# Attention with a modulated second layer: the second layer's product one step later, and another order of scores, V and AV

## The edit

Layer 1 of pair p-2 is now computed in step p, into `B`, in two halves behind the first and the second score round. V of p is computed in one piece at the end of step p, behind Q of p+1, into `A`. Half of K comes between the second and the third round, and the third round is followed by both AV products of p-1, which go to `A[:, 1]` and `B[:, 1]`. K lies in `A[:, 0:1]` and `att[:, 3]`, Q in `att[:, 1:3]`. On VectorE each half of the demodulation stands between maxima. `take_p` of the second batch now comes behind the load of `vrow`, which waits for V. On GpSimd the second `scale_y` comes behind the whole normalization of the second batch.

```diff
@@ banks
+        def k_columns(c):
+            return columns(A, c) if c < 2 else att[:, 3, 256 * (c - 2):256 * (c - 2) + 256]
+        def q_columns(c):
+            return columns(att[:, 1:3], c)
+        def av_bank(p, b):
+            if p.k >= PAIRS - 2:
+                return att[:, b, :]
+            return B[:, 1, :] if b else A[:, 1, :]
+        def v_bank(p, b):
+            return (A if 1 < p.k < PAIRS - 1 else B)[:, b, :]
@@ sync, step
-                    sp.wait_ge(v_kept, p.count(2, 2))
-                    load_vrow(p.at(1))
...
+                sp.wait_ge(v_kept, p.count(2, 2))
+                load_vrow(p.at(1))
                 take_p(p, 1)
@@ gpsimd, step
-                if ahead:
-                    normalize(p, 1, range(0, 1))
-                if back and ahead:
-                    scale_y(p.at(-1), 1)
-                normalize(p, 1, range(1 if ahead else 0, NC))
-                if not ahead:
+                normalize(p, 1, range(NC))
+                if back:
                     scale_y(p.at(-1), 1)
@@ scalar, step
-                if back:
-                    keep_yx_hi(p.at(-1), 1)
                 if ahead:
                     keep_q_hi(p.at(1), 0)
                     keep_q_hi(p.at(1), 1)
+                if back:
+                    keep_yx_hi(p.at(-1), 1)
@@ vector, step
                 keep_scores(p, 0)
                 row_max(p, 0, 0, 6)
+                if p.k == 2:
+                    dve.wait_ge(dn_newton, 4)
+                if p.k > 1:
+                    demodulate(p.at(-2), B, range(0, 1))
                 keep_scores(p, 1)
                 row_max(p, 0, 6, H)
+                row_max(p, 1, 0, 8)
+                if p.k > 1:
+                    demodulate(p.at(-2), B, range(1, 2))
+                else:
+                    keep_v(p, 0)
+                    keep_v(p, 1)
                 keep_scores(p, 2)
-                row_max(p, 1, 0, H)
...
+                row_max(p, 1, 8, H)
+                keep_aT_lo(p.at(-1), 0)
                 invert_sum(p, 0)
+                keep_aT_lo(p.at(-1), 1)
+                first_residual(p.at(-1), 0)
+                transpose_blocks(p, 0)
+                first_residual(p.at(-1), 1)
+                invert_sum(p, 1)
+                keep_k_lo(p.at(1))
+                keep_q_lo(p.at(1), 0)
+                transpose_blocks(p, 1)
+                keep_q_lo(p.at(1), 1)
+                keep_yx_lo(p.at(-1), 0)
+                keep_yx_lo(p.at(-1), 1)
+                if p.k > 1:
+                    keep_v(p, 0)
                     keep_v(p, 1)
@@ tensor, step
+                ready_for_scores(p)
+                score_round(p, 0)
+                if back and p.k > 1:
+                    modulated(p.at(-2), B, chunks=range(0, 2))
+                else:
+                    for _ in early_v.pop():
+                        pass
+                score_round(p, 1)
+                if p.k > 1:
+                    modulated(p.at(-2), B, chunks=range(2, NC))
+                project_k(p.at(1), 0)
+                score_round(p, 2)
+                attend(p.at(-1), 0)
+                if p.k > 1:
+                    pe.wait_ge(out_done, p.at(-2).count(2, 2))
+                else:
+                    pe.wait_ge(v_kept, p.count(2, 2))
+                attend(p.at(-1), 1)
                 pe.wait_ge(s_kept, p.count(8, 8))
+                project_k(p.at(1), 1)
...
                 for b in range(2):
-                    pe.wait_ge(v_kept, p.count(2, b + 1))
-                    if back:
-                        project_out(p.at(-1), b)
-                if ahead:
-                    project_q(p.at(1), back)
-                    pe.wait_ge(klo_done, p.at(1).count(1, 1))
-                if not back:
-                    pe.wait_ge(dn_step, 1)
-                if back and p.at(1).k < LAST.k:
-                    modulated(p.at(-1), A)
+                    project_out(p.at(-1), b)
+                project_q(p.at(1), back)
+                if p.k > 1:
+                    pe.wait_ge(klo_half, p.at(1).count(1, 1))
+                    for _ in project_v(p):
+                        pass
```

More of the change, by code:

```diff
@@ L167, in build @@
         floor_done = sem("floor_done")
-        klo_done, qlo_done = sem("klo_done"), sem("qlo_done")
+        klo_half, klo_done, qlo_done = sem("klo_half"), sem("klo_done"), sem("qlo_done")
         rowmax_done, max_done = sem("rowmax_done"), sem("max_done")
@@ L430, in keep_q_hi @@
                 for c in range(2 * half, 2 * half + 2):
-                    last = nc.scalar.activation(qc_hi[:, c, :], columns(B, c), ACT.Identity, bias=qbias[:, c:c + 1])
+                    last = nc.scalar.activation(qc_hi[:, c, :], q_columns(c), ACT.Identity, bias=qbias[:, c:c + 1])
                 last.then_inc(qhi_done, 1)
@@ L438, in keep_k_hi @@
                     nc.scalar.activation(k_hi[:, c, :, 0:P],
-                                         columns(A, c).rearrange("p (b t) -> p b t", b=2), ACT.Identity,
+                                         k_columns(c).rearrange("p (b t) -> p b t", b=2), ACT.Identity,
                                          bias=kbias[:, c:c + 1])
@@ L542, in keep_aT_hi @@
                 for c in range(NC):
-                    last = nc.scalar.activation(aT_hi[:, b, c, :], att[:, b, P * c:P * c + P], ACT.Identity,
+                    last = nc.scalar.activation(aT_hi[:, b, c, :], av_bank(p, b)[:, P * c:P * c + P], ACT.Identity,
                                                 bias=vimgT[:, p.batch() + b, c:c + 1])
@@ L574, in splits_low, with keep_k_lo @@
                 return nc.vector.tensor_tensor(out_ap, in_ap, hi_ap.bitcast(F32), ALU.subtract)
-            def keep_k_lo(p):
+            def keep_k_lo(p, halves=range(NC)):
                 dve.wait_ge(khi_done, p.count(1, 1))
-                for c in range(NC):
-                    nc.vector.scalar_tensor_tensor(
-                        out=k_lo[:, c, :, 0:P], in0=columns(A, c).rearrange("p (b t) -> p b t", b=2),
+                for c in halves:
+                    last = nc.vector.scalar_tensor_tensor(
+                        out=k_lo[:, c, :, 0:P], in0=k_columns(c).rearrange("p (b t) -> p b t", b=2),
                         scalar=kbias[:, c:c + 1], in1=k_hi[:, c, :, 0:P].bitcast(F32), op0=ALU.add, op1=ALU.subtract)
+                    if c == 1:
+                        last.then_inc(klo_half, 1)
+                if halves[-1] < NC - 1:
+                    return
                 nc.vector.tensor_tensor(
@@ L592, in keep_q_lo @@
                     last = nc.vector.scalar_tensor_tensor(
-                        out=qc_lo[:, c, :], in0=columns(B, c), scalar=qbias[:, c:c + 1],
+                        out=qc_lo[:, c, :], in0=q_columns(c), scalar=qbias[:, c:c + 1],
                         in1=qc_hi[:, c, :].bitcast(F32), op0=ALU.add, op1=ALU.subtract)
@@ L600, in keep_v @@
                 dve.wait_ge(v_done, p.count(2, b + 1))
-                nc.vector.tensor_tensor(v[:, p.slot, b, :], B[:, b, :], vrow[:, b, :], ALU.add).then_inc(v_kept, 1)
+                nc.vector.tensor_tensor(v[:, p.slot, b, :], v_bank(p, b), vrow[:, b, :], ALU.add).then_inc(v_kept, 1)
             def keep_scores(p, r):
@@ L679, in keep_aT_lo @@
                     last = nc.vector.scalar_tensor_tensor(
-                        out=aT_lo[:, b, c, :], in0=att[:, b, P * c:P * c + P],
+                        out=aT_lo[:, b, c, :], in0=av_bank(p, b)[:, P * c:P * c + P],
                         scalar=vimgT[:, p.batch() + b, c:c + 1], in1=aT_hi[:, b, c, :].bitcast(F32),
@@ L756, in step @@
                     return first_step(p)
+                if not ahead:
+                    keep_scores(p, 0)
+                    row_max(p, 0, 0, 6)
+                    keep_scores(p, 1)
+                    row_max(p, 0, 6, H)
+                    keep_scores(p, 2)
+                    row_max(p, 1, 0, H)
+                    return last_step(p)
                 keep_scores(p, 0)
                 row_max(p, 0, 0, 6)
+                if p.k == 2:
+                    dve.wait_ge(dn_newton, 4)
@@ L759, in step @@
+                if p.k > 1:
+                    demodulate(p.at(-2), B, range(0, 1))
                 keep_scores(p, 1)
                 row_max(p, 0, 6, H)
-                keep_scores(p, 2)
-                row_max(p, 1, 0, H)
-                if not ahead:
-                    return last_step(p)
-                keep_v(p, 0)
-                if back:
-                    keep_aT_lo(p.at(-1), 0)
-                invert_sum(p, 0)
-                if back:
-                    keep_v(p, 1)
-                    keep_aT_lo(p.at(-1), 1)
-                    first_residual(p.at(-1), 0)
@@ L773, in step @@
[L773 to L778, removed]
-                if ahead:
[L780 to L790, removed]
+                row_max(p, 1, 0, 8)
[4 more added lines that the diff above has]
+                    keep_v(p, 1)
+                keep_scores(p, 2)
```

(80 more changed lines are left out.)

## The computation

```python
q, k, v = split(x @ w_qkv + b)                    # per token
k = concat([k_img, k]); v = concat([v_img, v])    # 129 keys
scores = where(causal, q @ k.T / sqrt(32), -10000) + mask
attn = softmax(scores) @ v
x1 = x + attn @ c_proj_w + c_proj_b               # layer 0
w = scale * weight * y;  w = w * rsqrt(sum(w * w) + 1e-8)
out = x1 + (w @ x1.reshape(in_f, img)).reshape(...)   # layer 1, modulated
```

## The kernel as it stood

| What | us |
|---|---|
| time, median of 3 (2226.19 to 2226.69) | 2226.29 |
| the profiled execution | 2226.85 |
| its span in the trace | 2225.0 |
| busy PE / DVE / ACT / POOL, whole span | 2201.1 / 1893.7 / 1283.8 / 1059.7 |
| one step, from score start to score start (1086.02 to 1119.97) | 33.95 |
| busy in that step: PE / DVE / ACT / POOL | 33.95 / 29.35 / 19.72 / 16.41 |
| start to start of plain products: 256 columns / 512 columns / scores | 0.12 / 0.23 / 0.11 |
| negated maxima of the first batch start (1094.56), exponentials start (1094.77), end of the second batch's (about 1109.15) | |
| aT_hi of the first batch (start 1099.42) | 1.10 |

### Profiler output for the unedited kernel

How to read it: one execution, slowest core, us unless ns; L and a number is a source line. 1 busy time by engine, 2 the same in 40 slices (tenths; PEclk the granted TensorE clock), 3 DMA queues, 4 the chain that set the end, 5 groups by cost and what they waited for, 6 DMA issues and landing times.

```text
span 2225.0 us, 60738 instructions
## 1 busy us (share of the span) xinstructions
PE 2201.1 (99%) x22636; PEld 1974.8 (89%) x22636; DVE 1893.7 (85%) x6738; ACT 1283.8 (58%) x5404; POOL 1059.7 (48%) x849
## 2 busy tenths in 40 slices
PE   7999999999999999999999999999999999999998
PEld 7898898988989988989889899889898998898887
DVE  6888888888888888888888888888888888888886
ACT  6465565565664655655656646556556466465563
POOL 3454544544534545445445345454354453554543
PEclk9999999999999999999999999999999999999999
DMA  5766666666667667566666676675666766766653
GB/s 210 208 181 189 200 177 195 202 186 195 189 180 204 182 187 203 176 195 202 186 195 191 178 207 179 189 202 174 195 201 184 198 189 180 204 181 187 202 168 95
DMA packets 165815, 419.71 MB, mean 189 GB/s; under 512 B 15632, under 2 KB 32784, under 8 KB 149008
## 3 DMA queue, kind: packets, MB, share of 16 engines
q1 hardware_dynamic: 165520, 415.83, 64.3%
HBM read 249.83 MB, written 165.94 MB: 187 GB/s over the span
## 4 chain that ended last, share of the span: by engine, by line
PE 94%; DVE 2%; DMA 2%; issue 1%; SPq 0%; POOL 0%; ACT 0%; POOLq 0%; DVEq 0%
PE B L876 16%; PE A L833 11%; PE B L835 11%; PE B L833 11%; PE B L834 11%; PE A L835 10%; PE A L834 10%; PE att L900 9%; PE att L916 5%; DMA p_blocks<-pB 1%; DMA pT<-p_blocks 1%; DVE S L615 0%; DVE S L625 0%; DVE pB L643 0%; DMA S<-in_wqkv 0%
## 5 line engine op out<-in xcount | busy, mean ns | idle before, releaser
L448 ACT ACTIVATE S<-S,nmax 128x129 f32<-128x129 f32 x2048 | 795.7, 405 | 792.0 <-DVE nmax L632 792.0
L365 POOL TENSOR_TENSOR S<-S,rz 128x512 f32<-128x512 f32 x512 | 555.5, 1110 | 1098.3 <-DVE rz L636 1098.3
L625 DVE CUSTOM_DVE_ANT_0 S<-S,maskb 128x129 f32<-128x129 f32 x2048 | 453.4, 287 | 18.6
L448 ACT ACTIVATION_READ_ACCUMULATOR S<-S,nmax 128x1 f32 x2048 | 415.0, 203 | 0.0
L615 DVE TENSOR_TENSOR S<-att,causal_scale 128x1032 f32<-128x1032 f32 (+2 forms) x256 | 308.8, 1226 | 13.2 <-PE att L900 5.9
L833 PE MATMUL A<-xT_hi,w_hi 128*128 128x256 f32 x1024 | 293.3, 286 | 0.3 <-DVE w_lo L574 0.2
L643 DVE STREAM_TRANSPOSE pB<-S 128x2048 f32<-128x2048 f32 x126 | 289.9, 2301 | 2.0 <-POOL S L365 2.0
L833 PE MATMUL B<-xT_hi,w_hi 128*128 128x256 f32 x1024 | 286.2, 280 | 2.3 <-DVE v L601 2.3
L835 PE MATMUL B<-xT_hi,w_lo 128*128 128x256 f32 x1024 | 286.4, 280 | 0.0
L834 PE MATMUL A<-xT_lo,w_hi 128*128 128x256 f32 x1024 | 286.0, 279 | 0.0
L835 PE MATMUL A<-xT_hi,w_lo 128*128 128x256 f32 x1024 | 285.9, 279 | 0.0
(11 more groups left out here) (102 smaller groups left out, 5274.4 us busy)
## 6 DMA issues: line engine op xcount, KB each, us to landing
p_blocks<-pB SPq DMA_DIRECT2D x126, 1024.0 KB, 4.9
pT<-p_blocks SPq DMA_DIRECT2D x504, 256.0 KB, 5.2
xT<-in_xt SPq DMA_DIRECT2D x64, 512.0 KB, 4.9
xin<-in_x SPq DMA_DIRECT2D x64, 512.0 KB, 6.1
vrow<-v_rows SPq DMA_DIRECT2D x64, 512.0 KB, 4.0
out<-xb SPq DMA_DIRECT2D x63, 512.0 KB, 6.7
maskb<-in_mask SPq DMA_DIRECT2D x64, 128.0 KB, 6.8
S<-in_wqkv SPq DMA_DIRECT2D x4, 512.0 KB, 8.0
```

Of the source, the lines that this page charges most:

```text
L365: nc.gpsimd.tensor_tensor(s, s, rz[:, b, heads].unsqueeze(2).to_broadcast([P, HC, P]), ALU.mult).then_inc(norm_done, 1)
L448: last = nc.scalar.activation(S[b][:, h, :], S[b][:, h, :], ACT.Exp, bias=nmax[:, b, h:h + 1], accum_out=zsum[:, b, h:h + 1])
L625: last = nc.vector.tensor_tensor_reduce(out=S[b][:, h, :], in0=S[b][:, h, :], in1=maskb[:, p.slot, b, :], scale=1.0, scalar=LOWEST, op0=AL ...
```

## Forecast, written ahead of the run

TensorE was taken to bound the 33.95 us step; an array change saves 0.2 to 0.3 us, waits take about half, so 0.16 us per step remain, 10 us in all: 2216 us, range 2206 to 2231.

## Timing with the edit

New time over old: 1.0098, so slower.

The changed kernel takes 2247.40 us (median of 4, 2246.72 to 2249.03), the kernel before 2226.24 us on the same chip. The ratio of the times is 1.0098, with a 95% interval of 1.0083 to 1.0113: about 21 us slower. The spans differ by as much, 2244.9 against 2225.0 us, at a granted clock of 0.998 and 0.996, so the clock is no part of it.

The account below looks back on a forecast made before the run.

Parts of the forecast that it names:

- TensorE bounds the kernel: Steady step: TensorE is busy for the whole 33.95 us between score starts; only fewer TensorE cycles, without added waits, shorten it.
- One change of array shape goes: Third score round directly ahead of AV: one exit and one entry go, saving 0.2 to 0.3 us a step, 12 to 18 us.
- aT_lo comes 0.1 to 0.3 us after TensorE wants it: First batch, ahead of the output projection: aT_lo arrives late, and waits take about half the saving, leaving 0.16 us per step.
- The half demodulation ahead of the first maxima delays them: On VectorE, 1.1 us of demodulation now precedes the first maxima; exponentials, aT_hi and aT_lo follow from them.
- The second circle: From scores through maxima, exponentials, normalization, block transpose, q_lo, yx_lo and V to next scores: about 33.8 us, VectorE just keeps up.
- DMAs have 3 us of room: The loads were expected to have 3 us to spare in the changed order.
- The way to the other side: VectorE's new order closes a circle of 34.2 us through aT_lo, and the kernel takes 2240 us; chance of slower 0.15.

## Review

### Why the prediction was wrong

The main cause: the change put VectorE on the path that closes each step. The demodulation, 2.1 us, moved from the border of two steps into VectorE's work between the first score copy and aT_lo (the low part of the attention output, which the output projection needs), and one maximum there is held 0.31 us by GpSimd's xT_lo, which the late V pushed beside it; in return a copy of V, 0.6 us, left this stretch. VectorE works 15.80 us without a wait, aT_lo ends at 17.16 us behind the score start (15.70 before), and TensorE waits 0.51 us a step for VectorE, where the array change that went saves only 0.18. The net is 0.31 us in 59 steps, 18 of the 21 us. With three quarters of the demodulation left out the step fell to 33.72 us and the kernel to 2219.55 us, under the 2226.5 us of the kernel before. With the demodulation whole and the held maximum set free, by splitting xT_lo by batch and starting it behind yx_lo, the step was 33.96 us and the kernel took 2228.17 us.

Point by point:

- *TensorE bounds the kernel, and only fewer of its cycles or an added wait can move the time.* Right for the kernel before; both terms were the right ones to weigh.
- *One change of array shape goes, worth 0.2 to 0.3 us a step, 12 to 18 us in all.* Right in kind, measured just under the low end: V and layer 1 went from 11.83 to 11.65 us. From scores straight into AV took 0.21 us, the upper end of what was estimated for it. That is 11 us over 59 steps. The Trainium skill, "TensorEngine Tiling (Array Packing)", section "Key Properties", says that a change of tiling mode drains TensorE; the 0.21 us between scores and AV, both tiled but in different shapes, where 0.11 is plain, agrees with a cost at such a change, though no row shows the draining itself.
- *aT_lo comes 0.1 to 0.3 us after TensorE wants it, and such waits take half of the saving, so that 0.16 us a step remain.* This is the step that failed, by its size. The wait for aT_lo by itself, 0.25 us, lies in the stated 0.1 to 0.3. But by then TensorE had already lost 0.16 us, most of it to the third copy of scores, and the projection's second product started 0.10 us late; neither was a term. Waits came to 0.51 us a step, more than the whole saving and not half of it. The sum also took the durations of VectorE's operations from a trace in which GpSimd was elsewhere at that time. That xT_lo would now run beside the first maximum, and hold it 0.31 us in each step, was in no term. Without this hold the waits were still as large as the saving: the kernel with xT_lo split and timed has a step of 33.96 us, where 33.95 was the kernel before.
- *The half demodulation ahead of the first maxima delays them, and exponentials and aT_hi carry the delay to aT_lo.* Only half of the way was right. aT_hi was ready 0.19 us before VectorE came to aT_lo; what aT_lo waited for was VectorE's own queue. The other path was close behind: with aT_lo put ahead of the last eight maxima VectorE waited 0.36 us for aT_hi. Moving that half behind the maxima of the first batch started the exponentials 0.43 us earlier and made the kernel slower (2278.82 us), as VectorE then stood idle 0.51 us for the second score round.
- *The second circle (scores, second batch's exponentials and normalization, block transpose, low parts, V, next scores) sums to about 33.8 us.* Not contradicted: VectorE was idle for 0.48 us ahead of the first copy of scores in the changed kernel, so this circle was not the one that closed.
- *DMAs have 3 us of room.* Nearly right. Issuing the last load of pT ahead of the load of vrow left the median step at 34.27 us. A few steps were up to 0.8 us longer for late pT, as one was in the kernel before; what makes the DMA late in just those steps stays open.
- *The way to the other side: VectorE's order closes a circle of 34.2 us through aT_lo.* This is what happened, at 34.26. It was priced at 2240 us, and slower had a chance of 0.15; the hold by GpSimd wasn't part of it, and with the hold set free the step was 33.96 us, so the nearness of 34.2 to 34.26 is in part luck. Both cases rested on the same few tenths, and a rest of 0.16 us from terms of 0.3 and 0.1 to 0.3, each known to 0.1 at best, didn't carry a chance of 0.60 for faster.

### What to carry to other kernels

Where one engine is full and the others look 15% free, ask of each move not how busy the other engine is but how long it works without a pause between the first thing that it gets from the full engine and the last thing that it owes to it. Add the full engine's part back to that stretch: if the sum exceeds the step, each tenth added there costs a tenth of every step, and work that fills a hole in the stretch is free, while the same work behind the hole isn't. And when a producer is moved later, look at what its buffer holds back on engines that nobody thought of, and at which operations with two SBUF inputs they will then run beside.

### What the runs showed of the hardware that was not expected

- A VectorE operation with two SBUF inputs that started 0.45 us before the end of a GpSimd operation took 0.60 us in place of 0.29 (61 cases), and two yx_lo took 2.58 us in place of 1.5. Copies with one PSUM input beside the same GpSimd operation kept their 1.77 us. GpSimd's side of it was longer too: half an xT_lo beside yx_lo took 1.73 us, and 1.29 us alone.
- A wait on TensorE costs more than its length: behind the 0.24 us wait the output projection's second product started 0.34 us after the first, where 0.23 is plain. Where the projection didn't wait (aT_lo ahead of the last maxima) it was 0.23.
- The 24 products of the second half of K are 0.118 us apart in some steps and 0.113 in others of the same kernel, at the same clock: 2.93 or 2.83 us where nothing waits. Of 60 steps, 3 were the fast kind in the kernel before, 14 in the changed one, 36 with xT_lo split and timed, and 41 with a quarter of the demodulation. Nothing in the traces says why, and it isn't explained here.
